# Attention: score and exponent products of one head in 64-row halves of the TensorE array

## What was changed

Filler rows go: a product has 48 rows (51 with the maxima). Even heads lie in partitions 0 to 63 of `qs` and `ks`, odd heads in 64 to 127, so a product uses one 64-row half of the array. The units of a half of the heads are regrouped so that each has heads of one side, and the score product of unit j (`SCORES`) takes the opposite side to the exponent product of unit j and comes right behind it. A mask product of 128 rows and 128 columns per head becomes two of 64 rows and 64 columns per head, one instruction each for all heads of a unit, and the four mask instructions of a unit alternate between the halves. Stacks and maxima are loaded side by side: 24 stack DMAs of 32 KB for each half instead of 12 of 64 KB, and two DMAs of maxima instead of one. The memset of `qs` goes, that of `ks` covers 32 rows of each side and moves from GpSimd to VectorE. `probs` has 22 slots as before, reused in another order. Weights, cos and sin tables are reordered in the same way.

```diff
-    K_QK = 72
+    K_QK = len(PAIRS) * DH
     K_ALL = K_QK + 3
 
-    FILLS = [(w, (h,)) for w in range(2) for h in range(4)] + [(2, (0, 1)), (2, (2, 3)), (3, (0, 1, 2, 3))]
+    ROWS = P // 2
     GROUPS = H // 4
-    UNITS = GROUPS * len(FILLS)
+    HALF = H // 2
+    side_of = lambda h: h % 2
+    FILLS = ([(w, (h,)) for w in range(2) for h in range(4)] + [(2, (0, 2)), (2, (1, 3)), (3, (0, 2, 4, 6)), (3, (1, 3, 5, 7))]
+             + [(w, (h,)) for w in range(2) for h in range(4, 8)] + [(2, (4, 6)), (2, (5, 7))])
+    SCORES = [FILLS[l ^ 1] for l in range(len(FILLS))]
+    RING = len(FILLS)
+    UNITS = 2 * RING
+    G_END = (12, RING)
+    WIDE = 10
...
-        mask_qk = sb("mask_qk", [P, P], BF16)
-        mask_kq = sb("mask_kq", [P, P], BF16)
+        mask_qk = sb("mask_qk", [P, 2, P + ROWS], BF16)
+        mask_kq = sb("mask_kq", [P, 2, P + ROWS], BF16)
...
-        qs = [sb(f"qs{k}", [K_ALL, H, N], BF16) for k in range(2)]
-        ks = [sb(f"ks{k}", [K_ALL, H, N], BF16) for k in range(2)]
+        qs = [sb(f"qs{k}", [P, H // 2, N], BF16) for k in range(2)]
+        ks = [sb(f"ks{k}", [P, H // 2, N], BF16) for k in range(2)]
...
-        probs = sb("probs", [P, 2 * RING, N])
+        probs = sb("probs", [P, RING, N])
...
-        BLOCKS = 2 * len(PAIRS)
+        BLOCKS = 2 * 2 * len(PAIRS)
...
-                        sp.dma_start(stacks[k][n * DH:(n + 1) * DH, f * HALF:(f + 1) * HALF, :],
-                                     parts[side][f * P // 2:(f + 1) * P // 2, pair[side], :]).then_inc(stack_in[f], 16)
+                        for r in range(2):
+                            at, of = r * ROWS + n * DH, f * ROWS + r * ROWS // 2
+                            sp.dma_start(stacks[k][at:at + DH, f * HALF // 2:(f + 1) * HALF // 2, :],
+                                         parts[side][of:of + ROWS // 2, pair[side], :]).then_inc(stack_in[f], 16)
 
             def maxima(f, k, n):
 
                 sp.wait_ge(mT_ready, n * 2 + (f + 1))
-                sp.dma_start(qs[k][K_QK:K_ALL, f * HALF:(f + 1) * HALF, :], mT[f][:, :]).then_inc(m_in[f], 16)
+                for r in range(2):
+                    sp.dma_start(qs[k][r * ROWS + K_QK:r * ROWS + K_ALL, f * HALF // 2:(f + 1) * HALF // 2, :],
+                                 mT[f][r * 3 * HALF // 2:(r + 1) * 3 * HALF // 2, :]).then_inc(m_in[f], 16)
...
+        def set_stacks(engine, k):
+
+            for r in range(2):
+                engine.memset(ks[k][r * ROWS + ROWS // 2:(r + 1) * ROWS, :, :], -1.0).then_inc(stacks_set[k], 1)
...
-                            act.wait_ge(pv_done, s * GROUPS + (g + 1))
-                        act.activation(probs[:, slot_of(j), 0:n], ps_exp[j % 2][:, 0:n], ACT.Exp,
+                            act.wait_ge(pv_done, s * GROUPS + (2 * f + 1))
+                        if j % RING == WIDE:
+                            act.wait_ge(pv_done, s * GROUPS + (2 * f + 2))
+                        act.activation(probs[:, j % RING, 0:n], ps_exp[j % 2][:, 0:n], ACT.Exp,
...
+            def products(out, stationary, moving, k, rows, fill, base, tile_of, spread_of):
+
+                w, heads = fill
+                n, r = width_of(w), side_of(heads[0])
+                for a, hh in enumerate(heads):
+                    at = (base + hh) // 2
+                    last = pe.matmul(out[:, a * n:(a + 1) * n], stationary[k][r * ROWS:r * ROWS + rows, at, tile_of(w)],
+                                     moving[k][r * ROWS:r * ROWS + rows, at, spread_of(w)], start=(a == 0), stop=False)
+
+            def mask(out, table, fill, part, at):
+
+                w, heads = fill
+                n, r = width_of(w), side_of(heads[0])
+                tile = out[:, 0:len(heads) * n].rearrange("p (a c) -> p a c", c=n)[:, :, at:at + ROWS]
+                rows = slice(r * ROWS, (r + 1) * ROWS)
+                return pe.matmul(tile, table[rows, part, 0:P], along(table[rows, part, P:P + ROWS], 1, len(heads)),
+                                 start=False, stop=(part == 1))
...
+            def score_products(k, n, j):
+
+                products(score_bank(n, j), qs, ks, k, K_QK, SCORES[j % RING], HALF * (j // RING), last_tile, first_keys)
+
+            def score_mask(n, j, part):
+
+                fill = SCORES[j % RING]
+                last = mask(score_bank(n, j), mask_qk, fill, part, width_of(fill[0]) - P + part * ROWS)
+                if part == 1:
+                    last.then_inc(score_psum, 1)
...
+                    def exponent_free(j):
+
                         pe.wait_ge(exp_ready, s * UNITS + (j + 1))
-                        if j % (UNITS // 2) == 0:
-                            pe.wait_ge(m_in[2 * j // UNITS], s * 16 + 16)
-                        for a, hh in enumerate(heads):
-                            out = ps_exp[j % 2][:, a * n:(a + 1) * n]
-                            pe.matmul(out, ks[k][:, 4 * g + hh, kt * P:(kt + 1) * P],
-                                      qs[k][:, 4 * g + hh, kt * P:N], start=True, stop=False)
-                            last = pe.matmul(out[:, 0:P], ident_b[:, :], mask_kq[:, :], start=False, stop=True)
-                        last.then_inc(exp_psum, 1)
+                        if j % RING == 0:
+                            pe.wait_ge(m_in[j // RING], s * 32 + 32)
+
+                    def exponent_products(j):
+
+                        products(ps_exp[j % 2], ks, qs, k, K_ALL, FILLS[j % RING], HALF * (j // RING), own_tile, later)
+
+                    def exponent_mask(j, part):
+
+                        last = mask(ps_exp[j % 2], mask_kq, FILLS[j % RING], part, part * ROWS)
+                        if part == 1:
+                            last.then_inc(exp_psum, 1)
...
-                        exponent(j)
-                        score(1 - k, s + 1, j)
+                        exponent_free(j)
+                        exponent_products(j)
+                        score_free(s + 1, j)
+                        score_products(1 - k, s + 1, j)
+                        for part in range(2):
+                            exponent_mask(j, part)
+                            score_mask(s + 1, j, part)
...
+    half = P // 2
+    one, none = np.eye(half, dtype=np.float32), np.zeros((half, half), np.float32)
+    upper, lower = np.triu(np.full((half, half), BIG, np.float32), 1), np.tril(np.full((half, half), BIG, np.float32), -1)
+    last, first = one.copy(), one.copy()
+    last[half - 1], first[0] = 0.0, 0.0
+    late = np.zeros((half, half), np.float32)
+    late[half - 1] = 1.0
+    early = np.zeros((half, half), np.float32)
+    early[0] = 1.0
+    upper_all, lower_all = upper.copy(), lower.copy()
+    upper_all[half - 1], lower_all[0] = BIG, BIG
+    pair = lambda a, b: np.tile(np.stack([np.concatenate(a, axis=1), np.concatenate(b, axis=1)], axis=1), (2, 1, 1)).astype(bf)
+    c["mask_qk"] = pair((one, none, upper), (late, last, upper_all))
+    c["mask_kq"] = pair((first, early, lower_all), (none, one, lower))
```

More of the change, by code:

```diff
@@ L540, in attention_stage @@
         v_new = sb("v_new", [P, NT, P])
-        qs = [sb(f"qs{k}", [K_ALL, H, N], BF16) for k in range(2)]
-        ks = [sb(f"ks{k}", [K_ALL, H, N], BF16) for k in range(2)]
+        qs = [sb(f"qs{k}", [P, H // 2, N], BF16) for k in range(2)]
+        ks = [sb(f"ks{k}", [P, H // 2, N], BF16) for k in range(2)]
         v_aug = [sb(f"v_aug{k}", [P, NT, H, V_W]) for k in range(2)]
         rowmax = sb("rowmax", [P, NT, H])
-        mparts = [sb(f"mparts{f}", [P, NT, P // HALF, HALF], BF16) for f in range(2)]
+        mparts = [sb(f"mparts{f}", [P, NT, P], BF16) for f in range(2)]
         mT = [sb(f"mT{f}", [3 * HALF, N], BF16) for f in range(2)]
-        probs = sb("probs", [P, 2 * RING, N])
+        probs = sb("probs", [P, RING, N])
         oT = sb("oT", [P, N])
@@ L638, in _, with set_values @@
                 sp.wait_ge(stack_in[f], 16 * BLOCKS * (NB + 2))
[L639 to L649, removed]
+            sp.wait_ge(m_in[0], 32 * (NB + 1))
+            sp.wait_ge(m_in[1], 32 * NB)
+        def set_stacks(engine, k):
+            for r in range(2):
+                engine.memset(ks[k][r * ROWS + ROWS // 2:(r + 1) * ROWS, :, :], -1.0).then_inc(stacks_set[k], 1)
+        def set_values(engine, k):
+            engine.memset(v_aug[k][:, :, :, :], 0.0).then_inc(stacks_set[k], 1)
+            engine.drain()
+            engine.memset(v_aug[k][:, :, :, DH:DH + 1], 1.0).then_inc(stacks_set[k], 1)
         @block.gpsimd
@@ L676, in _ @@
             inverse_std(1)
-            set_stacks(pool, 0, ((ks, -1.0),), True)
+            set_values(pool, 0)
             split(1, None, (0,))
@@ L680, in _ @@
             split(1, None, (1,))
-            set_stacks(pool, 1, ((ks, -1.0),), True)
+            set_values(pool, 1)
             split(2, 1)
@@ L780, in values, with score_free @@
                 last.then_inc(v_psum, 1)
-            def score(k, n, j):
-                g, (w, heads) = j // RING, FILLS[j % RING]
```

(55 more changed lines are left out.)

19 lines of the change are left out of this document (7 added, 12 removed).

## The computation

```python
qkv = einsum('bsi,oi->bso', layernorm(x), W_qkv)     # 16 heads of 8 channels
Q, K = apply_rope(Q), apply_rope(K)
scores = einsum('bhqd,bhkd->bhqk', Q, K) / sqrt(8)
scores = where(causal, scores, -inf)
attn = softmax(scores, axis=-1)
out = einsum('bhqk,bhkd->bhqd', attn, V)             # heads joined, then W_o
x = x + einsum('bsi,oi->bso', out, W_o)
```

## Where the time went without the edit

| | before |
|---|---|
| time, median of 3 runs | 2754.31 us (2748.04 to 2757.7) |
| the profiled execution | span 2751.6 us, granted TensorE clock 0.907 |
| PE (TensorE matmul) busy, whole program | 2275.7 us (83%) |
| DVE (VectorE) busy | 1961.6 us (71%) |
| ACT (ScalarE) busy | 1449.9 us (53%) |
| POOL (GpSimd) busy | 1262.5 us (46%) |
| score products L794, x1088 | 312.8 us |
| exponent products L857, x1024 | 289.7 us |
| their masks L796 and L859 | 223.6 us and 206.1 us |
| row maxima L955 (DVE) | 457.2 us |
| exponentials L740 (ACT) | 384.8 us |
| values weighed L874, x2048 | 151.1 us |

### Profiler output for the unedited kernel

One profiled execution on the slowest core, in us unless ns is written; L12 is line 12 of the kernel. 1 busy time (PEld: TensorE's weight loads), 2 busy tenths in 40 slices (PEclk: granted clock), 3 DMA queues, 4 the chain that ended last, 5 costly groups with the idle time before them and its releaser, 6 DMA issues. The chain is left out here.

```text
span 2751.6 us, 50793 instructions
## 1 busy us (share of the span) xinstructions
PE 2275.7 (83%) x14828; PEld 1676.2 (61%) x14828; DVE 1961.6 (71%) x5225; ACT 1449.9 (53%) x2918; POOL 1262.5 (46%) x1094
## 2 busy tenths in 40 slices
PE   6568999899898996868997999479988799799990
PEld 5535555555555554757776777367777677677770
DVE  6666676676766665769885777368887888676775
ACT  4204454555555554666765666345453777466660
POOL 3342221231222122626874555457775387645551
PEclk8758999999999998888998999789999889899995
DMA  2022122212211222520124666310100111356656
GB/s 67 15 34 38 25 35 31 33 25 37 37 25 30 36 33 51 173 74 28 42 77 169 222 221 214 105 31 23 30 15 0 40 39 46 132 184 217 212 201 184
DMA packets 140590, 222.37 MB, mean 81 GB/s; under 512 B 21326, under 2 KB 100992, under 8 KB 129883
## 3 DMA queue, kind: packets, MB, share of 16 engines
q1 hardware_dynamic: 122203, 185.46, 25.1%
q0 software_dynamic: 18176, 34.14, 3.7%
HBM read 136.75 MB, written 57.32 MB: 71 GB/s over the span
## 5 line engine op out<-in xcount | busy, mean ns | idle before, releaser
L955 DVE TENSOR_REDUCE attn_rowmax<-psum 128x1 f32<-128x512 f32 (+3 forms) x748 | 457.2, 637 | 260.9 <-PE psum L796 258.0
L740 ACT ACTIVATE attn_probs<-psum 128x512 f32<-128x512 f32 (+1 forms) x704 | 384.8, 560 | 463.1 <-PE psum L859 453.1
L794 PE MATMUL psum<-attn_ks,attn_qs 72*128 72x512 bf16 (+3 forms) x1088 | 312.8, 323 | 32.4 <-DVE attn_rowmax L955 26.3
L857 PE MATMUL psum<-attn_qs,attn_ks 75*128 75x512 bf16 (+3 forms) x1024 | 289.7, 315 | 31.8 <-issue 19.3
L796 PE MATMUL psum<-attn_mask_qk,attn_ident_b 128*128 128x128 bf16 x1088 | 223.6, 231 | 0.0
L1290 POOL DMA_INDIRECT experts_answers<-ffn1b_y_rows,ffn1b_out_row x156 | 155.8, 999 | 141.9 <-ACT ffn1b_y_rows L1360 104.1
L1290 POOL DMA_INDIRECT experts_answers<-ffn1a_y_rows,ffn1a_out_row x156 | 156.9, 1006 | 139.6 <-ACT ffn1a_y_rows L1360 99.7
L655 POOL TENSOR_TENSOR attn_rstd<-attn_var_eps,minus_half 128x4 f32<-128x4 f32 x18 | 18.4, 1019 | 421.5 <-DVE attn_var_eps L932 421.5
L859 PE MATMUL psum<-attn_mask_kq,attn_ident_b 128*128 128x128 bf16 x1024 | 206.1, 226 | 0.0
L794 PEld LDWEIGHTS psum<-attn_ks,attn_qs 72*128 72x128 bf16 x1088 | 112.3, 103 | 134.6 <-DVE attn_rowmax L955 82.4
L1658 DVE TENSOR_TENSOR ffn1a_hl<-ffn1a_h,ffn1a_hh 128x1024 fp32r<-128x1024 f32 x142 | 174.0, 1225 | 10.9 <-issue 0.4
(11 more groups left out here) (425 smaller groups left out, 6433.2 us busy)
## 6 DMA issues: line engine op xcount, KB each, us to landing
ffn1a_w_ring<-experts_packed SPq DMA_DIRECT2D x39, 1026.5 KB, 5.1
ffn1b_w_ring<-experts_packed SPq DMA_DIRECT2D x39, 1026.5 KB, 5.1
attn_qs<-attn_qparts SPq DMA_DIRECT2D x216, 64.0 KB
attn_ks<-attn_kparts SPq DMA_DIRECT2D x216, 64.0 KB
ffn1a_x_in<-experts_slots SPq DMA_DIRECT2D x39, 264.0 KB, 4.8
ffn1b_x_in<-experts_slots SPq DMA_DIRECT2D x39, 264.0 KB, 4.8
gla_answers<-experts_answers SPq DMA_DIRECT2D x32, 256.0 KB, 3.0
ffn1b_h<-experts_answers SPq DMA_DIRECT2D x16, 512.0 KB, 5.5
```

What stands on the lines that cost most here:

```text
L740: act.activation(probs[:, slot_of(j), 0:n], ps_exp[j % 2][:, 0:n], ACT.Exp, scale=SCALE).then_inc(exp_ready, 1)
L794: pe.matmul(out, qs[k][0:K_QK, 4 * g + hh, qt * P:(qt + 1) * P], ks[k][0:K_QK, 4 * g + hh, 0:n_keys], start=True, stop=False)
L857: pe.matmul(out, ks[k][:, 4 * g + hh, kt * P:(kt + 1) * P], qs[k][:, 4 * g + hh, kt * P:N], start=True, stop=False)
L955: dve.tensor_reduce(rowmax[:, NT - 1 - w, h:h + len(heads)], score_bank(n, j)[:, 0:len(heads) * width_of(w)].rearrange("p (a c) -> p a c", ...
```

## Forecast, written ahead of the run

The prediction took DMA issue and GpSimd's split, no longer TensorE, to bound a pass; -64 us in the loop, +14 us ahead and +8 us at the end sum to -42 us: 2712 us, range 2672 to 2778 us.

## On the chip

Run time went up by 2.0%.

| | before | after |
|---|---|---|
| time, median of 4 runs | 2751.64 us (2748.04 to 2757.7) | 2806.47 us (2800.12 to 2809.22) |
| ratio to before | | 1.0196 (95% interval 1.017 to 1.0223) |
| profiled span | 2751.6 us | 2803.8 us |
| first exponential of the loop starts at | 210.6 us | 221.9 us |
| last one | 1064.6 us | 1106.2 us |

So 11.3 us of the spans' difference of 52.2 us were lost ahead of the loop, 30.3 us in its 16 passes and 8.1 us from its end to the next stage; the other 2.5 us lie elsewhere in the program.

What follows compares the result with a forecast made beforehand.

Steps and rivals of the forecast that it cites:

- the overlap: In the loop, row halves run side by side: a 512-column score product (405 ns) and its mask hide under the exponent's.
- the terms outside the loop: Ahead of the loop, split 8 us later and first maxima 6 us, +14 us; at the end, last half stack, +8 us.
- VectorE and the weighing between units then hold a pass at 43 to 47 us: In a loop pass, once TensorE loses some 12 us of columns, VectorE and weighing set 43 to 47 us.
- a relief of TensorE put at 12 us a pass: In the loop, overlapping score products and masks take some 12 us of TensorE columns off each pass.
- the ring: In a pass, issue 31 us, maxima 3, landing 2 and GpSimd's split 12.5 close in about 49 us, the new limit.
- 0.65 us a DMA whatever its size: Stack DMA issue was taken to cost 0.65 us each, the same at half the bytes; two half stacks take 31 us.
- 16 passes at 49.5 us: The loop's 16 passes, at 49.5 us in place of 53.5 us each, were to save 64 us.

## Review

### Why the prediction was wrong

The forecast was 2712 us, faster, because TensorE would be relieved; the kernel took 2806.5 us, slower by 2% and outside the range.

**The main cause of the loss is the stack DMAs.** Twice as many DMAs, each of half the size, take longer to issue and land, and the split, the maxima and the next stage wait behind them. With the halves, the order and the small masks of the change in place but 13 stack DMAs in place of 24 for each half of the heads (each over 16 destination partitions, products filled to 64 rows), the kernel took 2748.5 us, 0.9997 of the time before (0.9981 to 1.0013). With 24 DMAs and nearly the same rows (61 and 64) it took 2802.0 us. Those 53.5 us are the change's loss. Most of it lies outside the loop: with 13 DMAs the first exponential came 25.4 us earlier than in the changed kernel and the next stage 11.7 us sooner behind the last one, while the 16 passes took 20.1 us less. Against the kernel before, 11.3 us were lost ahead of the loop (two half stacks took 36.7 us to land, against 25.6 us) and 8.1 us behind it. The number of issues sets the time of the changed kernel's stacks: they landed 1.8 us behind the last of 48 issues, which alone took 34.8 us. But the merged DMAs also go to 16 partitions in place of 8; the kernel before, with 24 issues to 8 partitions, landed 9.7 us behind the last issue, the 13-issue version 1.7 us. How much of the 53.5 us would remain with 13 issues to 8 partitions was not measured.

**Right: the overlap.** The prediction took it that products in opposite halves run side by side. They do: exponent and score products of 512 columns start at the same 639.91 us, and with all products of a unit on one side the kernel took 3003.4 us.

**Right in kind: the terms outside the loop.** +14 us ahead (8 for the split, 6 for the maxima) and +8 us behind were forecast; +11.3 and +8.1 us came. The first agreement is partly luck. The landing took 11.0 us longer, and TensorE's start came another 5.7 us later behind the split, together 16.7 us; 5.6 us of it did not show because the changed kernel issued its first stack that much earlier, which the prediction did not count.

**Wrong: "VectorE and the weighing between units then hold a pass at 43 to 47 us".** This step carried the gain, together with a relief of TensorE put at 12 us a pass. TensorE's work at full clock fell by 6.9 us, from 46.2 to 39.3 us, little more than half of that, and the units didn't get faster: the second half of a pass went from 20.2 to 19.9 us at a clock of nearly 1. With two PSUM banks a side, a unit can't go faster than its readers empty the banks. When the columns of the readers (row maxima and exponentials) were halved, the kernel before gained 4.5 us a pass (53.7 to 49.2), 2.0 of them in the second half at full clock, although TensorE was busy 92% of the time. High busy time of TensorE hid that the pass also hung on its readers, which were themselves not busy all the time (VectorE 78%, ScalarE 60% of the second half). With 13 stack DMAs in place of 24, where TensorE no longer waited for the maxima's DMA, the pass was still 54.4 us, far from 43 to 47. A cut of 6.8 us in TensorE's work by the small masks was worth 0.4 us. That readers count is shown; how a unit's time divides between TensorE and each reader stays open.

**Wrong: the ring "closes in about 49 us".** The ring is the chain of split, stack DMAs, maxima, pass start and first rotation that a pass waits for. In the pass measured it closed in 54.9 us: 20.1 us to the first rotation, 12.5 split, 18.2 issue, 1.5 maxima, 2.4 landing. One term was short and one wait was another. The issue, taken as 0.65 us a DMA whatever its size, was 0.71 to 0.78 us: 35.3 us for two half stacks, not 31. And GpSimd's split is released by the first rotation, in each of the 16 passes 4.3 to 8.8 us behind the last issue of the copies that the prediction had it wait for, with 2 us for landing. The rotation comes out of the pass itself, so anything that slows the first units lengthens the ring. With halved readers the floor showed: passes of 53.3 us, 4.3 us of each waiting for the maxima's DMA. In the changed kernel itself these waits were only 15.3 us in 14 passes. "16 passes at 49.5 us" were 55.7 us.

**Not foreseen: the clock.** TensorE was granted less: 0.86 over the loop in place of 0.94, 0.78 in place of 0.90 in the first half of a pass, which grew from 28.5 to 30.2 us. Work there is f32 transposes and projections, which gained nothing from halves and take nearly twice as long at 1.2 GHz (a projection pair 2.07 against 1.12 us). The Trainium skill, "TensorE: Matmul & The Clock Gate", Part 1, says that the clock follows how busy the engine has been; with its idle time up from 4.5 to 9.9 us a pass, that agrees. But it is not all: with no products side by side TensorE was busy 90% and was granted 0.75, and with the masks of 128 rows back it was busy 92%, as before the change, and was granted 0.90. How much of the 1.7 us is the clock and how much the second standstill below was not separated.

**Not foreseen: the end of the loop body.** TensorE stands still for 2 to 3.5 us there, with nothing shown that it waits for, before and after; in the changed form, once more behind the first unit. Twice the passes in a body won 12.4 us in the changed kernel and 7.7 us in the one before, a difference not clear of noise. Why there are two standstills is open.

### What to carry to other kernels

Before TensorE's work is cut, ask what it waits for next: halve the readers' columns in a throwaway kernel; if the time falls, TensorE's busy share alone is not the limit. When operands are laid out in array halves, count the DMAs that build them, price one of the new size by a trace, and choose the row order so that one DMA covers both halves; here that decided between 2806 and 2749 us. Products of about 50 rows that alternate one by one with products of 128 rows are a trap: the kernel before without its filler rows took 3432.2 us. Filler rows can be what keeps the array in one form. Grouping makes the changes fewer: the changed kernel with two products and then two masks of 128 rows took 2817.8 us.

### What the runs showed of the hardware

- Alternating 48/51-row products with 128-row masks cost 0.11 us at each change of form, about one weight load (0.10 us) that no longer hides under the product before it. The loop's clock was 0.64, and a pass of 53.7 us became one of 95.9 us (3432.2 us in all).
- Half-array products one after another on the same side were granted 0.74 of the clock at 90% busy, side by side 0.86 at 82%, full-array ones 0.94 at 92%. 13 more zero rows in each product raised 0.862 to 0.889.
- Two half stacks, 1.57 MB, landed in 36.7 us (48 DMAs of 32 KB to 8 partitions) and 25.6 us (24 of 64 KB to 8 partitions), and 1.70 MB in 18.3 us (26 of 64 KB to 16 partitions). Issuing them took 34.8, 15.9 and 16.6 us of it.
- Four ends of a loop body fewer won 7.7 us with the old instructions and 12.4 and 13.9 us with the new ones, 1.9 and 3.1 to 3.5 us each; the difference is not clear of noise.
